# Attention scores as four 64x64 array tiles, keys spread over 8 head columns instead of 16 and by GpSimd alone

## What was changed

The head column is 1 on the same 8 of 64 partitions in both halves, so that 8 copies of all 8 batches hold all 16 heads: heads 0 to 7 in partitions 0 to 63, heads 8 to 15 in partitions 64 to 127. Each score matmul uses one half of the partitions and 64 output rows: four 64x64 tiles of the array. A gate matmul of one column stands ahead of them. The copies are 8 of 512 columns per group, all by GpSimd in a steady group, into two whole buffers that alternate by group; VectorE makes 4 of the first group's 8, and ScalarE none. The score matmuls of a tile wait until all copies of their group are made.

```diff
-    CONST(c, "head")[:] = row[:, None] // DK == np.arange(H)[None]
+    CONST(c, "head")[:] = row[:, None] % S // DK == np.arange(HB)[None]
...
-            pe.wait_ge(s["kblk0"] if c < 2 else s["kblk1"], (past["kblk0"] if c < 2 else past["kblk1"]) + 2 * g + 2)
+            pe.wait_ge(s["kblk"], past["kblk"] + 2 * g + 2)
             if not (isinstance(t, int) and t < 2):
                 pe.wait_ge(s["exp"], past["exp"] + t - 1)
+            pe_gate(pe, k, 2 * (c % 2), 0)
             for n in range(2):
+                rows = slice(n * S, (n + 1) * S)
                 for b in range(2):
                     at = c * P + b * S
                     last = pe.matmul(k.bank[2 * (c % 2) + n][b * S:(b + 1) * S, :],
-                                     k.QT[gp][:, at:at + S],
-                                     k.Kblk[c // 2][:, 2 * (c % 2) + b, n * 8:(n + 1) * 8, :],
+                                     k.QT[gp][rows, at:at + S], k.Kblk[gp][rows, 2 * c + b, :, :],
                                      start=True, stop=True)
...
(scalar: block_keys and its calls are removed)
...
(vector: in the loop)
-                    if c == 1 and not last:
-                        block_keys(g + 1, range(12, H))
...
-                if c == 0 and not last and not self.rope:
-                    block_keys(g + 1, range(8, 12))
...
(gpsimd)
-        def block_keys(g):
+        def block_keys(g, gp, heads):
 
             pool.wait_ge(s["KT"], past["KT"] + (g + 1) * self.nq)
-            for half, done in enumerate((s["kblk0"], s["kblk1"])):
-                if half == 0 and isinstance(g, int) and g == 0 and not self.rope:
-                    continue
-                if not (isinstance(g, int) and g < 1):
-                    pool.wait_ge(s["scores"], past["scores"] + TPG * g - 2 + 2 * half)
-                spot = 0 if half == 0 else 3
-                pool.tensor_tensor(k.gate[:, spot:spot + 1], k.gate[:, 2:3], k.gate[:, 2:3], ALU.mult)
-                src = k.KT[:, half * GT // 2:(half + 1) * GT // 2].rearrange("p (b n) -> p b n", b=4)
-                for h in range(8):
-                    last = pool.tensor_scalar(k.Kblk[half][:, :, h, :], src, CONST(k.const, "head")[:, h:h + 1],
-                                              k.zero[:, 0:1], ALU.mult, ALU.add)
-                last.then_inc(done, 1)
+            if not (isinstance(g, int) and g < 2):
+                pool.wait_ge(s["scores"], past["scores"] + TPG * (g - 1))
+            pool.tensor_tensor(k.gate[:, 0:1], k.gate[:, 2:3], k.gate[:, 2:3], ALU.mult)
+            src = k.KT.rearrange("p (b n) -> p b n", b=GB)
+            for h in heads:
+                last = pool.tensor_scalar(k.Kblk[gp][:, :, h, :], src, CONST(k.const, "head")[:, h:h + 1],
+                                          k.zero[:, 0:1], ALU.mult, ALU.add)
+            last.then_inc(s["kblk"], 2 if len(heads) == HB else 1)
...
-def pe_gate(pe, k):
+def pe_gate(pe, k, bank=7, at=GT - 1):
...
-    pe.matmul(k.bank[7][0:1, GT - 1:GT], CONST(k.const, "ident")[:, 0:1], CONST(k.const, "ident")[:, 0:1],
+    pe.matmul(k.bank[bank][0:1, at:at + 1], CONST(k.const, "ident")[:, 0:1], CONST(k.const, "ident")[:, 0:1],
```

More of the change, by code:

```diff
@@ L33 @@
 PAIRS = H // 2
+HB = H // 2
 VW = DK + 1
@@ L73 @@
                 ("switch_b", E1), ("gate_bias", E3)])
-CONST = Columns([("ident", P), ("head", H), ("dist", S), ("causal", S), ("qcos", S), ("qsin", S),
+CONST = Columns([("ident", P), ("head", HB), ("dist", S), ("causal", S), ("qcos", S), ("qsin", S),
                  ("kcos", S), ("ksin", S), ("first", D2)])
@@ L153, in __init__ @@
             | {n: nq * GROUPS for n in ("q", "QT", "k", "KT")} | {n: GROUPS for n in ("v", "V")}
-            | {n: 2 * GROUPS for n in ("kblk0", "kblk1")}
+            | {"kblk": 2 * GROUPS}
             | {n: TILES for n in ("scores", "shifted", "exp", "pv", "attn")} | {n: 2 * TILES for n in ("pT", "PT")}
@@ L327, in evacuate @@
                 if not (isinstance(n, int) and n < 1):
-                    act.wait_ge(s["kblk0"], past["kblk0"] + 2 * n)
-                    act.wait_ge(s["kblk1"], past["kblk1"] + 2 * n)
+                    act.wait_ge(s["kblk"], past["kblk"] + 2 * n)
                 act.activation(k.KT[:, :], misc[:, :], ACT.Identity, bias=self.w("bk")).then_inc(s["KT"], 1)
@@ L353, in exp @@
                            ACT.Exp).then_inc(s["exp"], 1)
-        def block_keys(g, half, heads):
-            act.wait_ge(s["KT"], past["KT"] + (g + 1) * self.nq)
-            if not (isinstance(g, int) and g < 1):
-                act.wait_ge(s["scores"], past["scores"] + TPG * g - 2 + 2 * half)
-            src = k.KT[:, half * GT // 2:(half + 1) * GT // 2].rearrange("p (b n) -> p b n", b=4)
[L362 to L366, removed]
         def output(p, before=None):
@@ L384, in prologue @@
                 evacuate(what, 0, 0)
-            block_keys(0, 1, range(8, H))
             exp(0, 0)
@@ L394, in body @@
                 turned(t, c)
[L395 to L400, removed]
                 place(c, "B", g, gp, first, last)
@@ L404, in body @@
                 place(c, "C", g, gp, first, last)
-                if c == 0 and self.rope and not last:
-                    block_keys(g + 1, 0, range(8, 12))
         def tail():
@@ L471, in rotate @@
             if which == "k" and not second and not (isinstance(n, int) and n < 1):
-                dve.wait_ge(s["kblk0"], past["kblk0"] + 2 * n)
-                dve.wait_ge(s["kblk1"], past["kblk1"] + 2 * n)
+                dve.wait_ge(s["kblk"], past["kblk"] + 2 * n)
             trig = CONST(k.const, which + ("sin" if second else "cos")).unsqueeze(1).broadcast_to([P, GB, S])
@@ L481, in rotate, with block_keys @@
                 dve.tensor_tensor(dst, dst, part, ALU.add).then_inc(s[ready], 1)
[L483 to L489, removed]
+        def block_keys():
+            dve.wait_ge(s["KT"], past["KT"] + self.nq)
             if self.rope:
                 dve.drain()
-            src = k.KT[:, 0:GT // 2].rearrange("p (b n) -> p b n", b=4)
-            for h in heads:
+            src = k.KT.rearrange("p (b n) -> p b n", b=GB)
+            for h in range(HB // 2, HB):
                 last = dve.tensor_scalar(k.Kblk[0][:, :, h, :], src, CONST(k.const, "head")[:, h:h + 1], 0.0,
                                          ALU.mult, ALU.add)
-            if heads[-1] == H - 1:
-                last.then_inc(s["kblk0"], 2 if len(heads) == H else 1)
+            last.then_inc(s["kblk"], 1)
         def residual(p):
@@ L522, in prologue @@
                     rotate(what, 0, 0)
-            block_keys(0, range(8, H) if self.rope else range(H))
+            block_keys()
             shift(0, 0)
@@ L568, in gpsimd @@
         k, s, past = self.k, self.s, self.past
-        def block_keys(g):
+        def block_keys(g, gp, heads):
             pool.wait_ge(s["KT"], past["KT"] + (g + 1) * self.nq)
-            for half, done in enumerate((s["kblk0"], s["kblk1"])):
-                if half == 0 and isinstance(g, int) and g == 0 and not self.rope:
-                    continue
-                if not (isinstance(g, int) and g < 1):
-                    pool.wait_ge(s["scores"], past["scores"] + TPG * g - 2 + 2 * half)
-                spot = 0 if half == 0 else 3
-                pool.tensor_tensor(k.gate[:, spot:spot + 1], k.gate[:, 2:3], k.gate[:, 2:3], ALU.mult)
-                src = k.KT[:, half * GT // 2:(half + 1) * GT // 2].rearrange("p (b n) -> p b n", b=4)
-                for h in range(8):
-                    last = pool.tensor_scalar(k.Kblk[half][:, :, h, :], src, CONST(k.const, "head")[:, h:h + 1],
-                                              k.zero[:, 0:1], ALU.mult, ALU.add)
-                last.then_inc(done, 1)
+            if not (isinstance(g, int) and g < 2):
+                pool.wait_ge(s["scores"], past["scores"] + TPG * (g - 1))
+            pool.tensor_tensor(k.gate[:, 0:1], k.gate[:, 2:3], k.gate[:, 2:3], ALU.mult)
+            src = k.KT.rearrange("p (b n) -> p b n", b=GB)
+            for h in heads:
+                last = pool.tensor_scalar(k.Kblk[gp][:, :, h, :], src, CONST(k.const, "head")[:, h:h + 1],
+                                          k.zero[:, 0:1], ALU.mult, ALU.add)
+            last.then_inc(s["kblk"], 2 if len(heads) == HB else 1)
         def prologue():
             layer_rstd(pool, k, 0, s, past, self.rope)
-            block_keys(0)
+            block_keys(0, 0, range(HB // 2))
             layer_rstd(pool, k, 1, s, past, self.rope)
@@ L592, in body @@
             if not last:
-                block_keys(g + 1)
+                block_keys(g + 1, 1 - gp, range(HB))
                 layer_rstd(pool, k, g + 2, s, past, self.rope)
@@ L1890 @@
 F3_COLS = 2 * UP3 + sum(-(-groups * width // P) for _, _, groups, width in CHUNKS3) * D
-ATT_BUF = Columns([("probs0", H * S), ("probs1", H * S), ("PT0", H * S), ("PT1", H * S), ("Kblk0", 4 * H * S),
```

(5 more changed lines are left out.)

## The computation

```python
Q = proj(query, wq, bq)
K = proj(key, wk, bk)
V = proj(value, wv, bv)
scores = jnp.einsum('bhqd,bhkd->bhqk', Q, K) / jnp.sqrt(jnp.float32(Dk))
scores = scores + decay[None, None, :, :]
attn = jax.nn.softmax(scores, axis=-1)
ctx = jnp.einsum('bhqk,bhkd->bhqd', attn, V)
out = jnp.einsum('bsd,ed->bse', ctx.transpose(0, 2, 1, 3).reshape(B, S, D), wo) + bo
```

## Baseline

| what | before |
|---|---|
| time, median of 3 (lowest to highest) | 2506.07 us (2504.26 to 2509.34) |
| span of the profiled execution | 2502.4 us |
| PE, PEld | 2166.2 us (87%), 1677.5 us (67%) |
| DVE, ACT, POOL | 1654.9 us (66%), 1089.1 us (44%), 461.7 us (18%) |
| score matmuls, L183 | x1024 (two passes each), 256.6 us, mean 625 ns |
| key copies on GpSimd, L582 | x488 of 256 columns, 278.4 us, mean 584 ns |

### One profiled run, no edit

The page is one execution under the profiler, slowest core; times in us unless marked ns, Lnnn a source line. Parts: engine busy times, 40 slices in busy tenths (PEclk is TensorE's granted clock), DMA queues, the critical chain, the costliest instruction groups (busy, mean ns, idle before and its releaser), DMA issues.

```text
span 2502.4 us, 50843 instructions
## 1 busy us (share of the span) xinstructions
PE 2166.2 (87%) x17050; PEld 1677.5 (67%) x17050; DVE 1654.9 (66%) x4529; ACT 1089.1 (44%) x1867; POOL 461.7 (18%) x743
## 2 busy tenths in 40 slices
PE   6886688779999899799999986777898599999998
PEld 3454344568888556699999963444465588888888
DVE  6996788877777688533222246777887766666664
ACT  3654356522333377344444432222575243344443
POOL 3432344200000244000000002433453000000000
PEclk9998899989999999899999997978899699999999
DMA  2010000000000003000000011000000000000000
GB/s 82 14 68 1 1 1 0 1 1 1 0 0 0 15 17 138 1 1 0 0 0 0 0 39 30 1 0 0 22 13 1 1 1 1 1 1 1 1 0 35
DMA packets 7124, 30.55 MB, mean 12 GB/s; under 512 B 840, under 2 KB 848, under 8 KB 5840
## 3 DMA queue, kind: packets, MB, share of 16 engines
q1 hardware_dynamic: 6992, 28.96, 3.3%
HBM read 26.86 MB, written 2.10 MB: 12 GB/s over the span
## 4 chain that ended last, share of the span: by engine, by line
PE 57%; DVE 21%; issue 11%; DVEq 7%; ACT 2%; POOL 2%; DMA 1%; POOLq 0%; ACTq 0%; SPq 0%
PE psum L1205 13%; PE psum L117 6%; PE psum L119 6%; PE psum L118 6%; PE psum L183 5%; PE psum L1610 4%; DVE top L444 3%; PE psum L208 2%; PE psum L196 2%; PE psum L1599 2%; DVEq L457 2%; DVE psum L441 2%; DVE work L1691 2%; DVEq L442 1%; PE psum L245 1%
## 5 line engine op out<-in xcount | busy, mean ns | idle before, releaser
L628 POOL TENSOR_TENSOR rstd<-veps,minus_half 128x4 f32<-128x4 f32 x78 | 78.9, 1011 | 1473.4 <-DVE veps L621 1183.4
L1274 DVE SCALAR_TENSOR_TENSOR X<-psum,work,X 128x128 f32 (+1 forms) x512 | 144.8, 344 | 309.8 <-PE psum L1205 303.4
L183 PE MATMUL psum<-work 128*64 128x512 f32 x1024 | 256.6, 625 | 40.4 <-DVE work L494 27.6
L582 POOL TENSOR_SCALAR work<-work,const,zero 128x256 f32<-128x256 f32 x488 | 278.4, 584 | 0.2 <-issue 0.2
L1205 PEld LDWEIGHTS psum<-arena_b,work 128*128 128x128 f32 x2048 | 238.3, 192 | 4.9
L1205 PE MATMUL psum<-arena_b,work 128*128 128x128 f32 x2048 | 238.7, 275 | 0.0
L1247 ACT ACTIVATE work<-psum,arena_b 128x512 f32<-128x512 f32 x256 | 169.6, 688 | 152.7 <-PE psum L119 150.9
L117 PE MATMUL psum<-HThigh,f_high 128*128 (+1 forms) x512 | 216.4, 423 | 20.6 <-DVE work L1296 17.5
L1650 ACT ACTIVATE work<-psum 128x384 f32<-128x384 f32 (+1 forms) x192 | 102.6, 535 | 278.7 <-PE psum L119 278.7
L119 PE MATMUL psum<-HThigh,w_low 128*128 (+1 forms) x512 | 203.7, 398 | 0.0
L118 PE MATMUL psum<-HTlow,f_high 128*128 (+1 forms) x512 | 203.7, 398 | 0.0
(11 more groups left out here) (250 smaller groups left out, 4127.7 us busy)
## 6 DMA issues: line engine op xcount, KB each, us to landing
work<-ctx_t_dram SPq DMA_DIRECT2D x32, 256.0 KB, 2.9
arena_b<-f_w_dram SPq DMA_DIRECT2D x2, 2056.0 KB
arena_a<-f_w_dram SPq DMA_DIRECT2D x2, 2016.0 KB, 18.3
arena_a<-f_w_dram SPq DMA_DIRECT2D x2, 1536.0 KB, 8.3
X<-x_dram SPq DMA_DIRECT2D x1, 2048.0 KB, 12.7
work<-ctx_n_dram SPq DMA_DIRECT2D x8, 256.0 KB, 3.8
out_dram<-X SPq DMA_DIRECT2D x1, 2048.0 KB, 6.3
att_w<-att_w_dram SPq DMA_DIRECT2D x1, 1342.5 KB, 7.2
```

The costliest lines, as they stand in the source:

```text
L183: last = pe.matmul(k.bank[2 * (c % 2) + n][b * S:(b + 1) * S, :], k.QT[gp][:, at:at + S], k.Kblk[c // 2][:, 2 * (c % 2) + b, n * 8:(n + 1) ...
L582: last = pool.tensor_scalar(k.Kblk[half][:, :, h, :], src, CONST(k.const, "head")[:, h:h + 1], k.zero[:, 0:1], ALU.mult, ALU.add)
```

## Timing with the edit

The kernel now needs 1.7% less time.

The changed kernel takes 2463.4 us (median of 4 runs, 2460.18 to 2464.72) against 2505.16 us; the ratio is 0.983 with a 95% interval of 0.9816 to 0.9844. It is 1.7% faster, far more than forecast.

The account below looks back on a forecast made before the run. VectorE was taken as the bound in x0, with a loop through the engines limiting each group's gain. From 2506 us: x0 -8, x1 and x3 +3, f0 nothing, the four prologues about -1, giving 2500 us (2488 to 2516).

Parts of the forecast that it names:

- The sign of the total: Whole kernel: chances 0.45 faster by over 0.2%, 0.28 within 0.2%, 0.27 slower by over 0.2%.
- The price of a wide copy: GpSimd's eight copies of 512 columns: a little less than twice 4.50 us, estimated at 8.7 us with the gate.
- one path through the engines: Each group's loop: residual, key projection, KT, copies, scores of the next group's first tile, VectorE's passes over it, residual.
- the shorter scores: In x1 and x3, some 0.5 us of later waiting on TensorE is recovered per group.
- its sum for x1 and x3: VectorE's start 0.7 us later, 0.5 us of waiting recovered: +0.2 us in each of 14 groups, +3 us.
- both terms: In x1 and x3, per group: first scores 0.7 us after VectorE's present start; 0.5 us of later waiting on TensorE recovered.
- the forecast's way to slower: Copies over 9.2 us: x1, x3 lose 0.7 us a group, x0 gains only 0.6, f0's TensorE clock drops; 2512 us.
- the scores would halve: A tile's scores on TensorE go from 1.94 us to about 1.0 if the four array quarters work at once.
- The x0 term: In x0 VectorE, the bound, starts on the next group's scores 1.2 us earlier in 7 groups: -8 us.
- a risk that the forecast saw for f0 alone: In f0, TensorE's longer wait lowers its clock; part of the strongest way to slower, 2512 us.
- f0 was forecast at nothing: In f0 scores end near 412.4, before VectorE is ready at 413.45: no change.
- The claim for a steady group: In f0 copies end at about 411.3 and scores near 412.4, while VectorE isn't ready before 413.45.

## Afterwards

### Why the prediction was wrong

The forecast was 2500 us (2488 to 2516), a gain of 6; measured were 2463.4 us, a gain of 42. The sign of the total was right, but in x1 and x3, the attentions of blocks 1 and 3, a loss of 3 us was forecast and 28 us were gained.

**The main cause.** A group of x1 or x3 is one loop, from key projection to key projection. It has two parts: up to the first scores of the next group, and from there to the next key projection. The medians over the steady groups of x1, by the starts of these matmuls in the timelines:

| us | to the first scores | from there on | together |
|---|---|---|---|
| before | 9.1 | 11.8 | 20.9 |
| after | 8.5 | 10.3 | 18.9 |
| copies in two halves each (8.6 us for 6.0) | 11.1 | 10.1 | 21.2 |
| score matmuls issued twice (1.95 us for 1.09) | 8.7 | 12.4 | 21.1 |
| both | 11.0 | 12.4 | 23.4 |

Copies of 8.6 us lengthen the first part, score matmuls of 1.95 us the second. The change gains because the scores take 1.09 us where they took 1.94, which takes 1.5 us out of the second part, while the copies by GpSimd alone take only 6.0 us and so don't give it back in the first. Neither is enough without the other: with the copies lengthened to 8.6 us the kernel took 1.0076 times the time of before, and with the scores back at 1.95 us it took 0.9982 times, against 0.983 for the change. Short scores with the copies still shared by three engines were not tried.

**The price of a wide copy was the step that failed.** The forecast took 8.7 us for eight copies of 512 columns, from 4.50 us for eight of 256, because only a little of each instruction was thought fixed. They take 6.0 us. By the two rows, 256 more columns cost 0.19 us (6.01 / 8 less 4.50 / 8), so about 0.37 us of each of these copies is there whatever its width, two thirds of a narrow one. That the instructions cost more than their bytes was shown by doing the same bytes in 16 instructions: 8.59 us. By this row, with no copies on VectorE in either kernel, 256 more columns cost 0.21 us and 0.32 us are fixed. Relief from VectorE's copies is the smaller part: with as many copies on VectorE as before, eight wide ones on GpSimd still took only 6.6 us. The Trainium skill, "GPSIMD Engine Reference", section 3.1, gives 769 ns as measured for a 512-element operation; the median copy here took 768 ns, so it agrees at this width. Its rate of 1.8 cycles per element without a fixed part would give 384 ns at 256 elements (an estimate by that page), and the trace has 554.

**The work of TensorE was missing from the sum.** The forecast followed one path through the engines and put the shorter scores at 0.5 us less of waiting per group of x1 and x3. But TensorE was busy for 20.3 of the 20.9 us of such a group before, 18.0 of 18.9 after, and 21.1 of 21.1 with the scores issued twice. Shorter scores in all four tiles of a group empty a queue that was nearly full, by 2.3 us, and the group got 2.0 us shorter. (The kernel with the scores issued twice also keeps the four one-column matmuls, 0.12 us each from start to start; about 0.5 us by these, an estimate, is why its second part is longer than that of before.)

**With the forecast's own length of the copies its sum for x1 and x3 comes out, in part by luck.** It said 0.2 us more per group: VectorE starts on the next group's first scores 0.7 us later, and 0.5 us of later waiting is saved. With copies of 8.6 us the groups of x1 without a stretch at the lower clock took 21.2 us for 20.9. But VectorE's start came 1.2 us later (12.3 us after the key projection for 11.1) and the rest of the group took 0.9 us less: both terms were too small, and the errors nearly cancel. From there to the result it is the length of the copies, 2.3 us per group, in 14 groups about 32 us. The total of that kernel was 2519.6 us and not the 2500 of the forecast: f0, the attention in the feed-forward part of block 0, took 10 us more than before where nothing was forecast, x1 and x3 lost 8 us for 3 since some groups had such a stretch, and x0, the attention of block 0, gained 5 for 8. So the forecast's way to slower, wide copies that save next to nothing and a TensorE that falls to its lower clock, is what that kernel shows. That the scores would halve if four quarters of the array worked at once was right (1.94 to 1.09 us).

**The x0 term was right in size by luck.** x0 was forecast to gain 8 us and gained 7.9. But it was to be 1.2 us in each of seven groups, by an earlier start of VectorE. Instead 2.5 us had been gained by the end of the first group, the next two gained 1.5 and 2.7 us, the three after them only 0.3 to 0.6. There VectorE, freed of its copies, waited up to 2 us for a TensorE that had fallen to its lower clock level (granted clock 0.50) in 3.4 us of idle time. With that idle time filled with useless transposes the late groups took 22.7 us instead of 24.0, 3.8 us over three groups, and x0 gained another 5.2 us in all. So a part of x0's gain was lost to the clock, a risk that the forecast saw for f0 alone.

**f0 was forecast at nothing and gained 5.6 us**, 3.4 of them by the end of its first group. The claim for a steady group, that the copies end before VectorE is ready, was nearly right: 0.4 us a group. f0 too needs both halves of the change: with the scores back at 1.95 us it took 273.2 us (272.8 before, 267.1 after), and with copies of 8.6 us it took 282.9. What shortens its first group stays open, and so does what ScalarE, freed of its copies, has to do with it.

**Freeing VectorE was not the cause** in x1 and x3: with eight copies given back to it in each steady group, x1 took 19.2 us a group for 18.9, and all four attentions together were 5.5 us slower of the 41.7 gained. 3.8 of the 5.5 are x0's, about half of what it had gained. These copies had nothing to wait for, unlike the old ones, so the run bounds the work and not the old waits. Nor would still shorter copies help: with half of them left out a group of x1 stayed at 18.9 us.

### What to carry to other kernels

Price an instruction of another width from two widths, or bound it from both sides, before a sum rests on it: for an engine with a large fixed part, half as many instructions of twice the width are a gain in themselves. Where work goes in a loop through several engines, cut the loop at the handovers and ask of each part what sets it, and add up each engine's work in one round beside the path; two changes may each be worth nothing alone, because one gives back what the other takes. When an engine is relieved and then waits, look at the clock of the work behind that wait.

### What was not expected of the hardware

Doing more made x0 faster twice: with the scores issued twice its groups took 22.7 us, and with three times the transposes in one slot likewise, against 24.0. From 100 to 205 us TensorE's mean granted clock was 1.00 in both, and 0.89 in the changed kernel.

The last stage, behind x3, took 544 us instead of 564 in the kernel that only gave copies back to VectorE, though nothing in that stage was changed. View of the DMA traffic of the changed kernel from 1900 to 2440 us, and its waits of TensorE from 1950 to 2400 us (in total, times, longest):

```profile
q14 instruction: 33, 0.27, 0.2%
...
PE psum L1564 <- DVE work L1661: 28.8, 31, 3.0
```

The same two views of the kernel with VectorE's copies back, the first up to 2430 us:

```profile
q14 instruction: 9, 0.07, 0.0%
...
PE psum L1574 <- DVE work L1671: 14.9, 26, 0.7
```

In the changed kernel one step in an iteration of that stage's loop, from one set of transposes to the next, takes about 5.3 us, while the same step in the other kernel takes 2.4, and 24 fewer packets of instructions are loaded. In that step VectorE stands still with nothing in the profile that it waits for, five times in the stage; the kernel before stands five times at the same instruction, for 3.2 to 3.4 us. Timeline of the changed kernel, the first of them:

```profile
2059.81 0.69 DVE L1656 TENSOR_TENSOR work<-psum,work 128x512 f32<-128x512 f32 x1 [3.23 <-issue]
```

The Trainium skill, "Runtime: NRT & Kernel Launch", section "Instruction fetch mechanics", says that a taken branch to a target outside the instructions at hand forces a fetch before work goes on. The traces agree in that the stops come once an iteration, 67 us apart, and with the packets; that such a fetch is their cause, or that the place of the loop in the code decides it, wasn't tried. In other kernels the stages that no edit touched moved by up to 8 us together. So a change of a few instructions can move a kernel like this one by 0.8% far from where it acts, and small totals should be read by stage.
